# A two-layer graph network on one core: half of the first layer's edge blocks by gathered rows instead of one-hot products

### What is the reference?

```python
def _L0_gnn_ref(x, W, b, src, dst):
    neigh_sum = segment_sum(x[src], dst, num_segments=N)
    deg = segment_sum(ones_like(src), dst, num_segments=N)
    mean = neigh_sum / maximum(deg, 1.0)[:, None]
    neigh_agg = where(deg[:, None] > 0, mean, x)
    return relu(concatenate([x, neigh_agg], axis=-1) @ W.T + b)

x = layernorm(x + _L0_gnn_ref(x, L0_W, L0_b, src, dst))
x = layernorm(x + _L1_gnn_ref(x, edge_index, edge_type, node_type, W_Q, W_K, W_V, W_edge, mu))
return x
```

### Which lines change?

The first layer goes over 49 pairs of blocks. The second block of a pair is summed as before. The first is summed another way: GpSimd gathers the 2048 source rows of `x` (512 bytes each) by 16 indirect DMAs into `near`, which has two buffers for each half; VectorE compares each edge's destination with 64 node numbers (`belong`, two tiles of 128 x 512 in fp32); TensorE multiplies the two in 16 fp32 products of 64 x 129 (`run_sum`), eight for each half, and a second node product adds the two 64-node halves to the node sums. One tile is now begun and one finished in each step of the pipeline. The buffer of table rows, `kv_rows`, is one instead of two, and ScalarE writes the values into it, which GpSimd did.

```diff
         def first_sweep(e, ps_, start, body, end):
 
 
-            def step(g):
-                return Step(ps_ * NBLK + g, g)
+            def step(q, par, half):
+                return Step(ps_ * TILES + q, q, par, half)
 
             def tile(t, k, half):
                 return Tile(ps_ * TILES + t, t, k, ps_ * PAIRS[k] + half)
 
             start()
-            for g in range(3):
-                body(step(g), g % 2, None, None)
-            with e.Fori(0, LOOPS) as q:
-                for k in range(2):
-                    body(step(q * 4 + (2 * k + 3)), 1, tile(q * 2 + k, k, q), None)
-                    body(step(q * 4 + (2 * k + 4)), 0, None, tile(q * 2 + k, k, q))
-            t = 2 * LOOPS
-            body(step(NBLK - 3), 1, tile(t, 0, LOOPS), None)
-            body(step(NBLK - 2), 0, None, tile(t, 0, LOOPS))
-            body(step(NBLK - 1), 1, tile(t + 1, 1, LOOPS), None)
-            end(tile(t + 1, 1, LOOPS), tile(t + 2, 0, LOOPS + 1))
+            body(step(0, 0, 0), None, None)
+            body(step(1, 1, 0), tile(0, 0, 0), None)
+            with e.Fori(0, LOOPS) as i:
+                body(step(i * 2 + 2, 0, i + 1), tile(i * 2 + 1, 1, i), tile(i * 2, 0, i))
+                body(step(i * 2 + 3, 1, i + 1), tile(i * 2 + 2, 0, i + 1), tile(i * 2 + 1, 1, i))
+            for q in range(2 * LOOPS + 2, TILES):
+                body(step(q, q % 2, q // 2), tile(q - 1, (q - 1) % 2, (q - 1) // 2), tile(q - 2, q % 2, (q - 2) // 2))
+            end(tile(TILES - 2, 1, LOOPS + 1), tile(TILES - 1, 0, LOOPS + 2))
 
         static = lambda g: isinstance(g, int)
...
@@ -579,30 +595,47 @@
                 pool.tensor_scalar(we_s[:, e, :], we_s[:, e, :], mu_b[:, e:e + 1], SCALE, ALU.mult, ALU.mult
                                    ).then_inc(weights_ready, 1)
             pool.wait_ge(L["src"], 32)
+            count = passes(pool, 0)
+            pool.memset(near[:, :, :, D:GW], 1.0).then_inc(pool_step, 1)
+            pool.wait_ge(pool_step, 3)
+            pool.sem_inc(run_reset, 1)
+
+            def stage_run(n, q, v):
+
+                pool.tensor_copy(stage[:, v, :].bitcast(I32),
+                                 src_idx[:, bass.ds(q * (2 * COLS), COLS)].bitcast(I32)).then_inc(run_staged, 1)
+
+            def gather_run(n, q, v, last=False):
+
+                if not last:
+                    stage_run(n + 1, q + 1, (v + 1) % 4)
+                gate(pool, run_staged, n + 1)
+                for h in range(2):
+                    u = 2 * (v % 2) + h
+                    gate(pool, runs_ps, n * 2 + h + 1)
+                    for j in range(RUN):
+                        pool.indirect_dma_start(near[:, u, j, 0:D], None, x,
+                                                bass.IndirectOffsetOnAxis(ap=stage[:, v, h * RUN + j:h * RUN + j + 1], axis=0)
+                                                ).then_inc(run_rows[u], 16)
+
+            with pool.Fori(0, count) as ps_:
+                stage_run(ps_ * TILES, 0, 0)
+                with pool.Fori(0, QUADS) as i:
+                    for v in range(4):
+                        gather_run(ps_ * TILES + (i * 4 + v), i * 4 + v, v)
+                gather_run(ps_ * TILES + QUADS * 4, QUADS * 4, 0, last=True)
+                gate(pool, runs_ps, ps_ * (2 * TILES) + (2 * TILES + 4))
+                pool.inc_swdge_sem(run_rows, [16 * RUN * PAIRS[u // 2] for u in range(4)], mode="sub")
+                pool.sem_inc(run_reset, 1)
+                gate(pool, slots_ps, ps_ * TILES + (TILES + 2))
+                pool.memset(rel_nat.bitcast(I32)[:, blk], -4096).then_inc(nat_pads, 1)
+                pool.memset(key_i[:, blk], 0).then_inc(nat_pads, 1)
             pool.wait_ge(L["etype"], 32)
             ids = src_idx[:, 0:EDGE_COLS].bitcast(I32)
             key_ids = key_idx[:, 0:EDGE_COLS].bitcast(I32)
             pool.tensor_scalar(ids, ids, float(ET), None, ALU.mult).then_inc(pool_step, 1)
-            pool.wait_ge(pool_step, 3)
+            pool.wait_ge(pool_step, 4)
             pool.tensor_tensor(key_ids, ids, key_ids, ALU.add).then_inc(keys_ready, 1)
-
-            count = passes(pool, 0)
-
-            def spread_values(tile):
-                gate(pool, v_copied, tile.n + 2)
-                gate(pool, row_stored[tile.k], (tile.turn + 1) * 16)
-                pool.tensor_copy(kv_rows[tile.k][:, :, D:2 * D], v_rows.unsqueeze(1).broadcast_to([P, ET, D])
...
@@ -674,26 +708,48 @@
                 if h == TILES - 1:
                     mm.then_inc(slots_ps, 1)
 
-            def node_sum(n, par):
+            def place(added, kind):
+
+                pe.wait_ge(acc_added, added + 1)
+                for o in range(2):
+                    mm = pe.matmul(bank[4][:, o * GW:(o + 1) * GW], slot_hot[kind][:, o * P:(o + 1) * P],
+                                   slot_rows[kind], start=True, stop=True)
+                mm.then_inc(nodes_ps, 1)
+
+            def node_sum(n):
 
                 pe.wait_ge(slots_vec, n * 3 + 9)
-                pe.wait_ge(acc_added, n + 1)
-                for o in range(2):
-                    mm = pe.matmul(bank[4][:, o * (D + 1):(o + 1) * (D + 1)], slot_hot[par][:, o * P:(o + 1) * P],
-                                   slot_rows[par], start=True, stop=True)
-                mm.then_inc(nodes_ps, 1)
-
-            def transpose_x(tile):
+                place(n * 2 + 1, 0)
+
+            def run_node_sum(st):
+
+                pe.wait_ge(runs_copied, st.n + 2)
+                place(st.n * 2, 1)
+
+            def run_sum(st, h):
+                u = 2 * st.par + h
+                pe.wait_ge(belongs_ready, st.n * 2 + (h + 1))
+                pe.wait_ge(runs_copied, st.n + 1)
+                pe.wait_ge(acc_added, st.n * 2 + 1)
+                pe.wait_ge(run_rows[u], st.turn * (16 * RUN) + 16 * RUN)
+                for j in range(RUN):
+                    mm = pe.matmul(bank[4][h * WIN:(h + 1) * WIN, 2 * GW:3 * GW], belongs[h][:, j, :], near[:, u, j, :],
+                                   start=(j == 0), stop=(j == RUN - 1))
+                mm.then_inc(runs_ps, 1)
+
+            def transpose_x(tile, taken):
                 pe.wait_ge(x_loaded[tile.k], (tile.turn + 1) * 16)
-                pe.wait_ge(q_copied, tile.n + 1)
+                pe.wait_ge(q_copied, tile.n + taken)
+                pe.wait_ge(tile_vec, tile.n * TV + 1)
                 pe.transpose(bank[5][:, 0:P], x_tile[tile.k], identf[:, :]).then_inc(xT_ps, 1)
 
             def transpose_mean(tile):
-                pe.wait_ge(xT_copied, tile.n + 1)
+                pe.wait_ge(q_copied, tile.n + 2)
                 pe.wait_ge(mean_ready, tile.n + 1)
                 pe.transpose(bank[5][:, P:2 * P], mean_s, identf[:, :]).then_inc(meanT_ps, 1)
...
-            def l0(st, par, early, late):
-                more = not static(st.g) or st.g + 1 < NBLK
+            def l0(st, early, late):
+                more = not static(st.q) or st.q + 1 < TILES
                 for h in range(TILES):
                     for c in range(GCOLS):
                         if more and c * 12 // 5 == h:
                             pick(st.n + 1, c)
-                    if h == 8 and not (static(st.g) and st.g == 0):
-                        node_sum(st.n - 1, 1 - par)
+                    if h == 3 and early:
+                        node_sum(st.n - 1)
+                    if h == 9:
+                        run_sum(st, 0)
+                    if h == 13:
+                        run_sum(st, 1)
+                    if h == 19:
+                        run_node_sum(st)
                     if early:
-                        if h == 10:
-                            transpose_x(early)
-                        if h == 26:
+                        if h == 1:
+                            transpose_x(early, 1)
+                        if h == 31:
                             transpose_mean(early)
-                        if h == 36:
+                        if h == 37:
                             first_product(early)
                     if late:
-                        if h == 6:
+                        if h == 10:
                             transpose_typed(late)
-                        if h == 14:
+                        if h == 16:
                             project_keys(late)
-                        if h == 17:
-                            project_values(late)
-                        if h == 20:
+                        if h == 19:
+                            project_values(late, 2)
+                        if h == 22:
                             project_queries(late)
-                        if h == 27:
...
             def copy_projected(tile):
                 act.wait_ge(q_ps, tile.n + 1)
-                act.wait_ge(v_spread, tile.n + 1)
-                act.activation(v_rows, bank[5][:, 0:P], ACT.Copy).then_inc(v_copied, 1)
+                act.wait_ge(row_stored, tile.n * 16 + 16)
```

(183 more changed lines are left out.)

66 lines of the change are left out of this document (28 added, 38 removed).

### Where does the old version spend its time?

How to read it: one execution, slowest core, us unless ns; L and a number is a source line. 1 busy time by engine, 2 the same in 40 slices (tenths; PEclk the granted TensorE clock), 3 DMA queues, 4 the chain that set the end, 5 groups by cost and what they waited for, 6 DMA issues and landing times.

```text
span 4358.9 us, 65169 instructions
## 1 busy us (share of the span) xinstructions
PE 3265.2 (75%) x17382; PEld 2245.6 (52%) x17382; DVE 1966.8 (45%) x7136; ACT 1676.3 (38%) x3211; POOL 1612.1 (37%) x1680
## 2 busy tenths in 40 slices
PE   2999999999999963666666666666666766666677
PEld 1656666566656642455545444444454544544455
DVE  7666666666666641333333333333333333333334
ACT  3666666666666621222222222222222222222223
POOL 5000000000000026555555555555555555555552
PEclk8999999999999976666666666666666666666667
DMA  9011110101101022222222222222222222222221
GB/s 89 25 46 44 38 46 36 46 35 46 46 36 46 35 88 84 84 81 81 79 79 82 79 79 81 81 82 80 80 79 81 79 78 79 81 81 81 82 81 46
DMA packets 239977, 291.93 MB, mean 67 GB/s; under 512 B 135317, under 2 KB 183382, under 8 KB 233558
## 3 DMA queue, kind: packets, MB, share of 16 engines
q0 software_dynamic: 75440, 205.65, 16.6%
q1 hardware_dynamic: 157881, 81.62, 7.3%
q10 hardware_dynamic: 6508, 3.33, 0.3%
HBM read 229.43 MB, written 61.04 MB: 67 GB/s over the span
## 4 chain that ended last, share of the span: by engine, by line
another core or an unknown queue 31%; PE 26%; DVE 20%; issue 13%; DVEq 7%; POOL 1%; ACT 1%; ACTq 1%; DMA 0%; SPq 0%; POOLq 0%
PE banks L672 13%; PE banks L665 5%; DVEq L1314 5%; DVE cols L1377 3%; DVE sums L1173 2%; DVE sums L1172 1%; DVE scaled L1391 1%; PE banks L714 1%; DVE larger L1410 1%; PE banks L719 1%; PE banks L723 1%; DVE delta L1412 1%; PE banks L729 1%; PE banks L732 1%
## 5 line engine op out<-in xcount | busy, mean ns | idle before, releaser
L608 POOL DMA_INDIRECT ring<-kv_table,stage x1568 | 1496.5, 954 | 1216.1 <-PE banks L844 733.9
L672 PE MATMUL banks<-sums,negmax 128*128 128x385 bf16 x4802 | 1096.1, 327 | 0.0
L928 ACT ACTIVATE negmax<-banks 128x392 bf16<-128x392 f32 x1568 | 776.3, 498 | 488.1 <-PE banks L665 482.1
L818 PE MATMUL banks<-work,queries 128*64 128x512 f32 x784 | 536.8, 789 | 434.6 <-issue 433.3
L844 PE MATMUL banks<-work,ring 128*128 128x64 f32 x3136 | 666.7, 403 | 209.5 <-issue 204.8
L844 PEld LDWEIGHTS banks<-work,ring 128*128 128x128 f32 x3136 | 654.0, 317 | 290.6 <-issue 255.1
L672 PEld LDWEIGHTS banks<-sums,negmax 128*128 128x128 bf16 x4802 | 464.1, 97 | 306.0 <-issue 40.2
L1404 DVE COPY work<-banks 128x512 f32<-128x512 f32 x98 | 67.7, 691 | 1170.6 <-remote 1145.8
L594 POOL COPY ring<-ring 128x1024 f32<-128x1024 f32 x49 | 57.1, 1165 | 1447.2 <-ACT ring L954 1447.2
L1172 DVE TENSOR_SCALAR sums<-iota_n,keys_g 128x128 bf16<-128x128 bf16 x1568 | 427.7, 273 | 302.5 <-PE banks L665 273.9
L665 PE MATMUL banks<-sums 128*128 128x392 bf16 x1568 | 517.8, 331 | 58.9 <-DVE sums L1173 32.8
(11 more groups left out here) (220 smaller groups left out, 3228.4 us busy)
## 6 DMA issues: line engine op xcount, KB each, us to landing
kv_table<-ring SPq DMA_DIRECT2D x49, 1024.0 KB, 4.4
ring<-kv_table,stage POOLq DMA_INDIRECT x1568
queries<-queries_t SPq DMA_DIRECT2D x196, 32.0 KB
x_rows<-ring SPq DMA_DIRECT2D x49, 64.0 KB, 1.5
queries_t<-q_tile SPq DMA_DIRECT2D x49, 64.0 KB, 4.0
src_idx<-x_rows SPq DMA_DIRECT2D x98, 32.0 KB
out_dram<-src_idx SPq DMA_DIRECT2D x97, 32.0 KB
ring<-in_x_dram SPq DMA_DIRECT2D x48, 64.0 KB, 3.8
```

Source lines behind the costliest of these rows:

```text
L608: pool.indirect_dma_start(rows[u][:, j, :], None, table_, bass.IndirectOffsetOnAxis(ap=stage[:, u, j:j + 1], axis=0)).then_inc(s, 16)
L672: mm = pe.matmul(bank[2 + par][:, 0:3 * D + 1], picked[:, par, h, :], x_parts[:, h, 0:3 * D + 1], start=(h == 0), stop=(h == TILES - 1))
L818: mm = pe.matmul(scores[h * WIN:(h + 1) * WIN, q * 512:(q + 1) * 512], queries[:, old.u, h, :], keysT[:, g, :], start=False, stop=True, sk ...
L928: act.activation(picked[:, par, :, c * NW:(c + 1) * NW], bank[c % 2][:, 0:KEYS].rearrange("p (h w) -> p h w", w=NW), ACT.Copy).then_inc(pi ...
```

### How long did it take before?

| what | value |
|---|---|
| median of 3 runs | 4360.56 us |
| lowest, highest | 4359.08, 4366.06 us |
| the profiled execution's own time | 4360.72 us |
| its span | 4358.9 us |
| first blocks to the end of the first layer | about 109 to 1575 us |
| end of the first layer to the second layer's first gathers | about 1575 to 1604 us |
| second layer | about 1604 to 4359 us |
| busy over the span: TensorE, VectorE, ScalarE, GpSimd | 75%, 45%, 38%, 37% |

### What happened to the run time?

New time over old: 1.1145, so slower.

The changed kernel takes 4866.4 us (median of 8 runs, 4848.54 to 4880.31) where the kernel before takes 4364.71 us (8 runs): 1.1145 times as long, 95% interval 1.1123 to 1.1167. The profiled execution took 4850.43 us, its span is 4848.5 us.

A forecast was written before the change was run, and what follows sets the result against it. TensorE's instruction stream was taken to bound the first layer, 30.2 us a pair; 21.4 us of work plus two 2.5 us waits make about 26. Saving 205 us, less perhaps 10 at the start, gives 4160 us, range 4030 to 4260.

The forecast's parts named there:

- 20 us for 16, just underneath: GpSimd in the first layer: gathers issued 1.26 us apart, 20 us for a pair's 16, just under the 26 us pair.
- TensorE's own work, 21.4 us a pair: First layer: TensorE's work falls from about 28.7 to 21.4 us a pair, slot products and picks removed, 16 fp32 products added.
- The two waits, 2.5 us each: First layer, TensorE idle per pair: 2.5 us before the node product at h == 3, 2.5 us before the pick at h == 28.
- the 5.9 that the forecast adds up to: First product to node product: VectorE needs about 5 us to the typed rows, then 0.9 us more to join the parts.
- The wait for the one-hots: Between h == 19 and the pick at h == 28: VectorE needs about 6.5 us against 4 us of TensorE work, 2.5 us more.
- A pair of 26 us, a time of 4160 us: First layer: a pair falls from 30.2 to about 26 us, 205 us saved over 49 pairs; whole kernel 4160 us.
- The way to a slower kernel: First layer: new idle brings clock to a mean of 0.75, pair 33.5 us, about 4520 us; chance of slower 0.10.

### Why was the prediction wrong?

**The cause of the outcome.** While a run of indirect gathers is being issued, what TensorE has computed reaches the other engines late, and TensorE stands for lack of their answers: 14.8 us of a pair of 41 us. Over 42 pairs ScalarE waits 603.2 us, 14.4 a pair, for something that the profile doesn't show. Without the gathers the changed kernel takes 4262.6 us beside 4414 of the kernel before; with each indirect gather replaced by a plain DMA of as many bytes from the same engine and queue it takes 4185.9 us beside 4365.3, while indirect gathers of consecutive rows leave it at 4879.0 beside 4374.6; and the kernel before, given almost as many gathers (768 for 784) that nobody reads, goes from 4414 to 4987 us. With the same gathers spread over the pair the changed kernel took 4379.4 us beside 4414.

**The step that failed** is the one on GpSimd: "20 us for 16, just underneath". It counted the gathers as GpSimd's own time, which fits under a pair of 26 us, and took it that they cost the other engines nothing. The issue interval was right (1.25 us). The effect was to be seen in the trace of before, where the interval was read. Under the second layer's gathers its timeline has TensorE at one matmul record (half of an fp32 product) in 2.1 us, with nothing to wait for but "issue", and the kernel has no wait between these products. From 2.8 us behind the last gather they follow at 0.22 us each:

```profile
3020.25 0.26 PE L844 MATMUL banks<-work,ring 128*128 128x64 f32 x1 [1.17 <-issue]
3022.35 0.27 PE L844 MATMUL banks<-work,ring 128*128 128x64 f32 x1 [1.83 <-issue]
3024.18 0.95 POOL L608 DMA_INDIRECT ring<-kv_table,stage  x1 [0.30 <-issue]
3024.45 0.27 PE L844 MATMUL banks<-work,ring 128*128 128x64 f32 x1 [1.83 <-issue]
3026.54 0.27 PE L844 MATMUL banks<-work,ring 128*128 128x64 f32 x1 [1.83 <-issue]
3027.94 1.35 PE L844 MATMUL banks<-work,ring 128*128 128x64 f32 x6 [1.13 <-issue]
```

The page of before gave the same hint: 31% of its chain went to "another core or an unknown queue", on a program of one core. After the change it was 41%.

**TensorE's own work, 21.4 us a pair:** nearly right. With plain DMAs in place of the gathers, TensorE is busy for 22.3 us of a pair of 25.65 us at a granted clock of 1.00.

**The two waits, 2.5 us each** (for VectorE's joined parts, and for its one-hots): right in place, somewhat large. In the same kernel with plain DMAs, where the gathers' effect is away, all idle time of TensorE is 25.65 - 22.3 = 3.3 us in that pair. From the first product to the node product it took 6.2 us there (920.49 to 926.66), against the 5.9 that the forecast adds up to; but 1.4 us of that first wait end with the load of the tile of x (58.1 us in 41 pairs), which the forecast didn't name, and only 0.5 us with VectorE (20.9 us in 41). The wait for the one-hots is 1.5 us.

**A pair of 26 us, a time of 4160 us:** near for the kernel with plain DMAs (25.65 us at full clock, 26.8 us on average; 4185.9 us, within the range that was given), wrong for the kernel with gathers (40.95 us; 4866.4 us). The difference adds up: 25.65, plus 14.8 of stall, plus about 2.1 for the 4.2 us at a clock of 0.50 behind it, less 1.5 of the wait for one-hots that the stall covers (61.2 us in 41 pairs), is 41.05.

**The way to a slower kernel** was seen in the wrong place. The forecast had the clock fall behind the two waits, to a mean of 0.75 and 4520 us. The mean granted clock was 0.84; it fell behind the stall, and that is 2 of the 15 us. The stall came first. Without the stall, with plain DMAs, the clock did fall in 27 of 43 pairs, but only to a mean of 0.94, which cost 1.7 us in each.

**What stays open:** which part of the chip the indirect form occupies, and whether TensorE's products or only their signals are late. In the first layer the records have TensorE waiting for ScalarE; in the second they have it slow by itself. Nor does any run tell how long a run of gathers may be, or how far apart they must be, before it does harm: spreading them changed both.

### What carries over to other kernels?

An indirect gather has two prices: GpSimd's time, and what a run of gathers does to the engines beside it. Read the second from a stretch of the trace where gathers already run, as TensorE's rate under them against its rate behind them, before moving work onto gathers. If they can't be avoided, hand them out one by one against a count of TensorE's progress: here that alone took the changed kernel from about 11% slower than before to about the same time (4379.4 us, one run, against 4404.97 to 4426.89).

### What did the runs show of the hardware?

- Sixteen indirect gathers of 128 rows of 512 bytes, 1.25 us apart, made the answers to TensorE late within 5 us of the first issue (920.56 us; the pick of 925.19 us was copied at 927.66), and held TensorE up from 929 us until about 2.6 us behind the last. The same gathers 1.25 to 3.9 us apart left a pair of 28.2 us instead of 41.
- Plain DMAs of the same size from GpSimd's queue took 0.54 us of GpSimd each instead of 0.95, and left no stall. The Trainium skill's page "SBUF — State Buffer", section "Who interferes with whom", says that a DMA never contends with a compute engine. The runs agree in that neither SyncE's nor GpSimd's plain DMAs left a wait on "remote" in the first layer; with indirect ones TensorE lost 12 us a pair in the kernel before, where nothing waited for their data, and there the measurement decides.
- Behind 14.8 us of near idleness TensorE was granted 1.2 GHz (0.50) for about 4.2 us, and 2.4 GHz again after them.
